# Adaptive LayerNorm, gated cumulative mixer and SwiGLU on one core: another order of work in the first microseconds

**Profile.** One profiled execution on the slowest core, in us unless ns is written; L12 is line 12 of the kernel. 1 busy time (PEld: TensorE's weight loads), 2 busy tenths in 40 slices (PEclk: granted clock), 3 DMA queues, 4 the chain that ended last, 5 costly groups with the idle time before them and its releaser, 6 DMA issues.

```text
span 644.6 us, 14257 instructions
## 1 busy us (share of the span) xinstructions
PE 637.5 (99%) x5117; PEld 619.2 (96%) x5117; DVE 515.4 (80%) x940; ACT 297.4 (46%) x687; POOL 305.7 (47%) x264
## 2 busy tenths in 40 slices
PE   8899999999999999999999999999999999999998
PEld 5799999999999999999999999999999999999997
DVE  6898888779787778878879786888878878586465
ACT  6866654353534525354353634435354353533222
POOL 4786854453545444354543535444354543434320
PEclk9999999999999999999999999999999999999999
DMA  8455023242312424132242312424132242213100
GB/s 318 159 152 140 1 63 104 74 125 63 94 47 84 106 74 118 32 101 67 74 122 73 97 38 74 111 73 122 39 100 57 57 106 57 60 32 74 43 22 21
DMA packets 48713, 54.34 MB, mean 84 GB/s; under 512 B 5568, under 2 KB 29952, under 8 KB 48672
## 3 DMA queue, kind: packets, MB, share of 16 engines
q1 hardware_dynamic: 48528, 53.74, 30.0%
q10 hardware_dynamic: 144, 0.13, 0.1%
HBM read 39.34 MB, written 14.52 MB: 84 GB/s over the span
## 4 chain that ended last, share of the span: by engine, by line
PE 95%; DVE 2%; POOL 1%; ACT 1%; issue 1%; POOLq 0%; DVEq 0%; ACTq 0%
PE bank L1517 18%; PE bank L1518 18%; PE bank L1519 18%; PE bank L1542 9%; PE bank L1543 9%; PE bank L1544 9%; PE bank L1620 3%; PE bank L1622 3%; PE bank L1621 3%; POOL a_lo L551 1%; PE bank L1737 1%; PE bank L1742 1%; PE bank L1600 1%; POOL w_lo L346 1%; DVE den L1252 1%
## 5 line engine op out<-in xcount | busy, mean ns | idle before, releaser
L551 POOL TENSOR_TENSOR a_lo<-act,a_hi 128x512 fp32r<-128x512 f32 x123 | 166.4, 1353 | 219.9 <-ACT a_hi L728 218.3
L728 ACT ACTIVATE a_hi<-act 128x512 fp32r<-128x512 f32 x127 | 80.2, 631 | 220.0 <-DVE act L1067 219.9
L1517 PE MATMUL bank<-yT_hi,w_hi 128*128 128x256 f32 x512 | 143.4, 280 | 1.1 <-DVE yT_lo L1215 1.1
L1518 PE MATMUL bank<-h2T_lo,w_hi 128*128 128x256 f32 x512 | 143.4, 280 | 0.0
L1519 PE MATMUL bank<-h2T_hi,w_lo 128*128 128x256 f32 x512 | 143.1, 279 | 0.0
L1517 PE MATMUL bank<-h2T_hi,w_hi 128*128 128x256 f32 x512 | 143.1, 279 | 0.0
L1518 PE MATMUL bank<-yT_lo,w_hi 128*128 128x256 f32 x512 | 142.9, 279 | 0.0
L1519 PE MATMUL bank<-yT_hi,w_lo 128*128 128x256 f32 x512 | 142.8, 279 | 0.0
L1542 PE MATMUL bank<-w_hi,a_hi 128*128 128x256 f32 x496 | 139.4, 281 | 0.3 <-POOL a_lo L551 0.2
L1543 PE MATMUL bank<-w_lo,a_hi 128*128 128x256 f32 x496 | 139.5, 281 | 0.0
L1544 PE MATMUL bank<-w_hi,a_lo 128*128 128x256 f32 x496 | 139.4, 281 | 0.0
(11 more groups left out here) (163 smaller groups left out, 1046.1 us busy)
## 6 DMA issues: line engine op xcount, KB each, us to landing
rows<-mod_rows SPq DMA_DIRECT2D x30, 256.0 KB, 3.8
stage<-weights SPq DMA_DIRECT2D x27, 256.0 KB, 5.0
h_blocks_dram<-stage SPq DMA_DIRECT2D x104, 64.0 KB, 1.8
stage<-h_blocks_dram SPq DMA_DIRECT2D x26, 256.0 KB, 3.2
hx<-x SPq DMA_DIRECT2D x16, 256.0 KB, 4.1
x_again<-x SPq DMA_DIRECT2D x16, 256.0 KB, 3.9
out<-x SPq DMA_DIRECT2D x15, 256.0 KB, 2.1
y_blocks_dram<-stage SPq DMA_DIRECT2D x52, 64.0 KB, 1.8
```

The costliest lines, as they stand in the source:

```text
L551: pool.tensor_tensor(a_lo[:, s, :], act[:, s % NACT, :], a_hi[:, s, :].bitcast(F32), ALU.subtract).then_inc(alo_ready, 1)
L728: se.activation(a_hi[:, s, :], act[:, s % NACT, :], ACT.Copy).then_inc(ahi_ready, 1)
L1517: pe.matmul(out, w_hi[:, c:c + P], hi, start=k == 0, stop=False)
L1518: pe.matmul(out, w_hi[:, c:c + P], lo, start=False, stop=False)
```

**Old kernel.**

- median of three runs: 648.45 us
- profiled execution, its own time: 646.36 us
- its span in the trace: 644.6 us
- TensorE busy: 637.5 us (99%)
- VectorE busy: 515.4 us (80%)
- GpSimd busy: 305.7 us (47%)
- ScalarE busy: 297.4 us (46%)
- mean granted TensorE clock: 0.999

**Reference program.**

```python
# x: 16 samples x 256 tokens x 256; c: 16 x 256; wmod: 256 x 1536
mod = (silu(c) @ wmod).reshape(16, 6, 1, 256)
sa, ca, ga, sb, cb, gb = (mod[:, k] for k in range(6))
ga, gb = (sign(g) * maximum(abs(g), 0.25) for g in (ga, gb))
h = layernorm(x) * (1 + ca) + sa
# mixer: qkv = rms(h) @ w_qkv.T; q = rms(q); k = rms(k); w = exp(k)
#        y = sigmoid(q) * cumsum(w * v) / (cumsum(w) + 1e-6), sums over the tokens
#        u, g = y @ w_swiglu.T (2 x 1024); result h + (u * silu(g)) @ w_out.T
x = x + ga * mixer(h)
h = layernorm(x) * (1 + cb) + sb
x = x + gb * ((silu(h @ w_gate.T) * (h @ w_up.T)) @ w_down.T)
```

**Patch.**

- The first row weights (wmod's parts for h) arrive in two halves around x of sample 0. TensorE makes the rows on all partitions for sample 0 alone, 4 products of 128 x 256 where 4 of 128 x 512 stood; sample 1 gets its rows later by one product of 128 x 512 with the row matrix of all samples (rows_ps).
- The row matrix (the first all_rows) comes ahead of A(0), not behind it. The q, k, v products of sample 0 are done by part: k and v first, then the gates' features, then q. A(1) and T_first follow behind q.
- The second LayerNorm's rows (the second all_rows) move behind Q of sample 1 and ahead of Y_first.
- GpSimd does fewer splits ahead of y (3 and 4, where 3 to 6 stood); split(10) and ln1_scale(2) move behind low(s_step(0, 0), 0). The orders on ScalarE, VectorE and the DMA queue change with it; one warm-up product is dropped.

```diff
-WARMUP = 8
+WARMUP = 7
...
-        c_rep = junk[:, :, :].rearrange("p k (e m) -> p k e m", e=2)
+        c_rep = junk[:, :, 0:P]
+        second = gb_out[0:NBATCH, P:2 * P]
...
+        rep_ps = [up_ps[0], up_ps[1]]
+        q_ps, rows_ps = acc_o, acc_d
...
-            return (mps[1], h2T_hi, h2T_lo) if isinstance(b, int) and b == 1 else (mps[0], hT_hi, hT_lo)
+            return (up_ps[1], h2T_hi, h2T_lo) if isinstance(b, int) and b == 1 else (mps[0], hT_hi, hT_lo)
...
-            def load_wrow(r):
-                sp.dma_start(wrow, wmod_dram[r]).then_inc(wrow_loaded[r], 16)
+            def load_wrow_half(k):
+                sp.dma_start(wrow[:, k, :], wmod_dram[0][:, k, :]).then_inc(wrow_half[k], 16)
...
-            load_wrow(0)
+            load_wrow_half(0)
             load_x(at(0))
-            chunks(0, 1, 2, 3, 4)
+            load_wrow_half(1)
+            chunks(0, 1, 2)
             load_x(at(1))
-            chunks(5)
             sp.dma_start(wgate, wmod_dram[2]).then_inc(wgate_loaded, 16)
-            chunks(6, 7, 8)
-            sp.wait_ge(h_done, TPB)
+            chunks(3, 4, 5, 6, 7, 8)
+            sp.wait_ge(mod_ps, 1)
+            sp.dma_start(wrow, wmod_dram[1]).then_inc(wrow_loaded, 16)
+            chunks(9, 10)
+            store_rows(0)
             load_x(at(2))
-            chunks(9)
-            sp.wait_ge(mod_ps, 1)
-            load_wrow(1)
-            chunks(10, 11)
-            store_rows(0)
+            chunks(11)
             load_x_again(0)
...
             ln1_scale(0)
-            pool.wait_ge(h_done, TPB)
-            split(3, 4)
+            rms_scale(at(0))
+            qk_scale_first(1, rk_ready)
             ln1_scale(1)
-            rms_scale(at(0))
-            split(5)
-            qk_scale_first(1, rk_ready)
-            split(6)
+            split(3)
+            pool.wait_ge(wwlo_ready, 1)
+            split(4)
             qk_scale_first(0, rqk_ready)
             kv_first()
+            split(5)
             rms_scale(at(1))
+            split(6)
+            qk_scale(1)
+            split(7, 8)
+            pool.wait_ge(ww_sum, 2)
+            split(9)
+            low(s_step(0, 0), 0)
+            split(10)
             ln1_scale(2)
-            pool.wait_ge(y_ready, 1)
-            split(7)
-            qk_scale(1)
-            split(8)
-            pool.wait_ge(ww_sum, 2)
-            split(9, 10)
-            low(s_step(0, 0), 0)
             split(11)
             low(s_step(0, 1), 1)
             split(12, 13)
...
-                rows = (rows1, rows2)[e]
-                se.wait_ge(rep_ps, e + 1)
-                se.activation(rows[:, D:2 * D], up_ps[e][:, D:2 * D], ACT.Copy, scale=0.5,
-                              bias=1.0).then_inc(rep_ready, 1)
-                se.activation(rows[:, 0:D], up_ps[e][:, 0:D], ACT.Copy, scale=0.5).then_inc(rep_ready, 1)
+                se.wait_ge(rep_made, e + 1)
+                se.activation(rows1[:, half(1 - e)], rep_ps[e][:, 0:D], ACT.Copy, scale=0.5,
+                              bias=1.0 - e).then_inc(rep_ready, 1)
...
+            def squares_first(s):
+                for t in range(TPB):
+                    if s:
+                        src = up_ps[t][:, half(1)]
+                        se.wait_ge(k_ps, t + 1)
+                        se.wait_ge(hsq_ready, TPB)
+                    else:
+                        src = q_ps[:, half(t)]
+                        se.wait_ge(qk_ps, TPB)
+                        se.wait_ge(sq_done, TPB)
+                    se.activation(junk[:, t, :], src, ACT.Square,
+                                  accum_out=qk_sq[:, t, s:s + 1]).then_inc(sq_done, 1)
...
-            split(0)
             rep_part(0)
-            split(1, 2)
+            rep_part(1)
+            split(0, 1, 2)
             hT_hi_part(at(0))
+            h_squares(at(0))
             split(3)
-            rep_part(1)
+            squares_first(1)
             split(4)
-            h_squares(at(0))
-            rows_part(0)
-            split(5)
-            qk_squares(at(0), 0, 0)
-            split(6)
-            h_squares(at(1), [0])
-            qk_squares(at(0), 1, 1, (1, 0))
-            hT_hi_part(at(1))
             exp_first()
             ww_hi_first()
+            hT_hi_part(at(1))
+            squares_first(0)
+            split(5)
+            kv_first()
             tanh_q_first()
-            h_squares(at(1), [1])
-            kv_first()
-            rms_prep(at(1))
-            rows_part(1)
+            gate_first()
+            h_squares(at(1))
             qk_part(at(1), 0, 0)
-            split(7)
-            qk_squares(at(1), 1, 1, (0,))
+            split(6)
             yT_hi_first()
             v_out_part(at(1), 0, 0)
-            qk_squares(at(1), 1, 1, (1,))
-            qk_out_part(at(1), 1, 1)
+            qk_part(at(1), 1, 1)
             v_out_part(at(1), 1, 1)
-            split(8)
+            split(7)
             exp_part(at(1))
             tanh_s(0, 0)
+            rows_part()
+            split(8)
             split(9)
...
+                elif b:
+                    ve.wait_ge(rows_made, 1)
...
-            def qk_args_first():
+            def qk_args_first(s):
                 ve.wait_ge(ems_ready, 2)
-                for s, f in ((1, 1.0), (0, 4.0)):
-                    ve.wait_ge(sq_done, 2 * TPB - s)
-                    ve.scalar_tensor_tensor(out=qk_arg[:, :, s], in0=qk_sq[:, :, s], scalar=f / D,
-                                            in1=ems[:, 0, :, s], op0=ALU.mult, op1=ALU.add).then_inc(arg_ready, 1)
+                ve.wait_ge(sq_done, TPB if s else 2 * TPB)
+                ve.scalar_tensor_tensor(out=qk_arg[:, :, s], in0=qk_sq[:, :, s], scalar=(4.0, 1.0)[s] / D,
+                                        in1=ems[:, 0, :, s], op0=ALU.mult, op1=ALU.add).then_inc(arg_ready, 1)
+            def rows_first():
+                ve.wait_ge(mod_ps, 1)
+                for k in range(2):
+                    ve.tensor_scalar(rows_sb[0][:, half(k)], acc_o[0:NBATCH, half(k)], 0.5, float(k),
+                                     ALU.mult, ALU.add).then_inc(row_step, 1)
...
-                    out=c_rep[:, k, :, :], in0=c_th[:, k, 0:2].unsqueeze(2).to_broadcast([P, 2, P]),
-                    scalar=1.0, in1=c_sb[:, k, 0:2].unsqueeze(2).to_broadcast([P, 2, P]),
+                    out=c_rep[:, k, :], in0=c_th[:, k, 0:1].to_broadcast([P, P]),
+                    scalar=1.0, in1=c_sb[:, k, 0:1].to_broadcast([P, P]),
...
+            ve.tensor_copy(second, ident[0:NBATCH, 1:2].to_broadcast([NBATCH, P])).then_inc(cst_ready, 1)
+            ve.wait_ge(cst_ready, 2)
             ln1_stats(at(0))
-            split(0)
-            ln1_h(at(0), rows1)
-            split(1, 2)
+            ln1_scaled(at(0), rows1)
+            ln1_shifted(at(0), rows1)
+            split(0, 1)
             hT_lo_part(at(0))
-            ln1_stats(at(1))
+            split(2)
+            rows_first()
             rms_prep(at(0))
-            ln1_h(at(1), rows2)
-            ln1_bn(at(2))
-            qk_args_first()
-            ln1_var(at(2))
+            ln1_bn(at(1))
+            qk_args_first(1)
+            ln1_var(at(1))
+            ln1_scaled(at(1), rows_ps)
+            wv_first()
+            ln1_shifted(at(1), rows_ps)
+            ww_lo_first()
             hT_lo_part(at(1))
-            wv_first()
-            ww_lo_first()
+            qk_args_first(0)
             ww_sum_part(at(0))
             y_first()
+            rms_prep(at(1))
+            ln1_bn(at(2))
             yT_lo_first()
             gate_sign()
+            ln1_var(at(2))
+            gate_rows()
             qk_args(at(1))
-            gate_rows()
             wv_part(at(1))
...
+            def Q_first(q_alone):
+                dst = {1: [up_ps[t][:, half(1)] for t in range(TPB)], 2: [gt_ps[t][:, half(0)] for t in range(TPB)],
+                       0: [q_ps[:, half(t)] for t in range(TPB)]}
+                def terms(part, t, tokens, weights, fs, start=False, stop=False):
+                    for f in fs:
+                        c = QKV0 + (f * 3 + part) * D
+                        last = pe.matmul(dst[part][t], tokens[:, f, t * P:(t + 1) * P], weights[:, c:c + D],
+                                         start=start and f == 0, stop=stop and f == KD - 1)
+                    return last
+                if q_alone:
+                    pe.wait_ge(row_step, 2)
+                    for t in range(TPB):
+                        terms(0, t, hT_hi, w_hi, range(KD), start=True)
+                        terms(0, t, hT_lo, w_hi, range(KD))
+                        terms(0, t, hT_hi, w_lo, range(KD), stop=True).then_inc(qk_ps, 1)
+                    return
+                pe.wait_ge(hThi_ready, 1)
+                pe.wait_ge(rep_ready, 2)
+                pe.wait_ge(whi_ready, NCH_QKV)
+                pe.wait_ge(wlo_ready, 2)
+                for t in range(TPB):
```

(123 more changed lines are left out.)

**Outcome.** The edit hardly moved the run time (+0.35%).

| | before | after |
|---|---|---|
| median, ten runs each, side by side | 648.4 us (646.38 to 648.77) | 650.04 us (649.05 to 651.21) |
| ratio after to before | | 1.0035, 95% interval 1.0023 to 1.0047 |
| profiled execution, its own time | 646.36 us | 650.14 us |
| its span in the trace | 644.6 us | 648.4 us |
| mean granted TensorE clock of it | 0.999 | 0.997 |

A forecast was written before the change was run, and what follows sets the result against it. The prediction took TensorE, busy 99% of the span, as the bound, so only the fill could count. An earlier first low part (-0.8 us) and a longer GpSimd chain (+2.0) gave +1.2 on 648.4: 649.6 us, 8 in 10 for 647.4 to 651.0.

The forecast's parts named there:

- Only the fill counts: Whole kernel: TensorE is busy 99% of the span, so only the fill's length matters; TensorE is full from there on.
- The first products start near 10 us instead of 12: Start of the fill: sample 0's q, k and v products were to start near 10 us instead of 12.
- The row products: Head of the fill on TensorE: 3.72 us for two samples was to become 1.86 us.
- The mixer's first expansion: S(0, 0) on TensorE in the fill: was to start near 27.2 us instead of 28.5, 1.3 us earlier.
- The first low part starts at 35.2 us: low(0, 0) on GpSimd, late in the fill: was to start at about 35.2 us, only 0.8 us earlier.
- The stretch from the first to the fourth low part: GpSimd, low(0, 0) to the end of low(0, 3): two added operations, 1.30 and 0.69 us, make it 12.1 us.
- The wait for chunk 11: TensorE at the end of the fill: S(0, 3), which needs chunk 11, was to wait as well; no size given.
- The sum: Whole kernel: -0.8 + 2.0 = +1.2 us on 648.4, giving 649.6 us.
- The way to the other side: Rival: sample 1's scales early, low(0, 0) at about 33.5 us, TensorE keeps up to 1.3 us, 647.2 us; no own chance.

**Why the prediction was right on the total and wrong on half of its terms.**

The main cause of the measured slowdown is on GpSimd: one split and one small scale of sample 2 were moved behind the first low part of the activations, into a stretch where GpSimd has no idle time and TensorE waits at its end. From the first low part to the end of the fourth were 10.07 us before and 12.12 us after the change. Moving these two operations alone, in the kernel before, made it take 649.5 us beside 647.82 (ratio 1.0038, 1.0025 to 1.0051) and its span 1.9 us longer, about as much as the full change (ratio 1.0035, 1.0023 to 1.0047), with the same waits of TensorE at the tail. Putting them back in the changed kernel is no cure, though: the change also has two splits (5 and 6) behind y that stood ahead of it, so GpSimd has no idle time left just ahead of the first low part, which then starts 1.4 us later. By the medians 0.3 to 0.5 us came back, within the noise.

Point by point:

- **Only the fill counts, and nothing behind it gives the loss back.** Right: the last contraction of sample 0 started 3.6 us later (49.87 instead of 46.23), and the span grew by 3.8.
- **The first products start near 10 us instead of 12.** Nearly: 10.71 instead of 12.08, a gain of 1.4 us (10.16 to 11.38 in the traces of the variants). The row products, forecast at 1.86 us, took 3.10, because the second half of their weights was waited for, and the high part of h came 0.2 us late.
- **The mixer's first expansion starts at 27.2 us, 1.3 us earlier.** Wrong: 29.74, 1.2 us later. Two things were missed. First, TensorE's granted clock fell to 0.5 of full speed from about 17.2 to 20.6 us, 0.5 us behind a stretch of products with 16 rows and with 16 columns (3 us together). With the gates' features put behind q the clock stayed at 1.0 in all ten executions, everything behind came 1.8 us earlier (0.55 us of it from an earlier start of that execution), and the kernel took 648.41 us instead of 650.04. Second, the second all_rows (the second LayerNorm's rows, 1.89 us) stands ahead of y's transposes and ended at 27.6 us, when y had been there since 26.9; even with the full clock the expansion started at 27.94.
- **The first low part starts at 35.2 us, 0.8 us earlier.** Wrong: 37.61, 1.6 us later, and still 35.81 with the full clock. This is the step that failed most: with the full clock the reciprocals began 1.8 us earlier than before, and only 0.2 us was left at the first low part. The forecast let 0.5 us of its lead go on this path; 1.6 us went, nearly all of it before GpSimd made the scales of sample 1 (28.93 us, against 29.06 in the kernel before). VectorE had more in its list there, with a 128 x 2 operation that took 1.24 us beside a split on GpSimd instead of 0.16. But with that work taken off VectorE's path the first low part came only 0.25 us earlier: TensorE's all_rows and ScalarE's squares stood behind it. ScalarE's rows and two splits ahead of the high part of sample 1's sums come behind that point, and held this part for 0.4 us (its input was there at 34.35, it started at 34.79); nothing was run with them alone.
- **The stretch from the first to the fourth low part grows by 2.0 us to 12.1.** Right: 12.12, and 12.1 as well when the two operations were moved in the kernel before. The wait for chunk 11, which the prediction named without a price, came too: 0.9 us.
- **The sum, +1.2 us to 649.6.** The median went up by 1.6, to 650.04, but the terms do not stand for what they say. They were read from a profiled execution of 646.36 us with the full clock and added to a median of 648.4 us. The kernel before lost the clock in 22 of 47 executions, at a cost of about 1.7 us (648.5 against 646.8), and the changed one in nine of ten. No trace shows where the kernel before loses it. So the median before already held a loss of the size that the changed kernel has in nearly every execution, while the term for it in the sum was nothing; in the traces the first low part came 1.6 us later and not 0.8 us earlier. That the total is only 0.4 us off is luck in this respect. At the full clock on both sides the terms were -0.2 + 2.0 = +1.8 us, against 1.8 us for the last contraction of sample 0 and 2.0 us for the span. A reader who had taken the profiled 646.36 as the base would have forecast 647.6 and been 2.5 us low.
- **The way to the other side, a first low part at 33.5 us and 647.2 us.** It did not happen, and no run came near: the earliest start seen was 35.56.

What stays open: putting the two operations back in the changed kernel did not recover the 2 us. With the gates' features behind q it took 647.89 us with them put back and 648.41 without: the stretch fell to 10.0 us, but the first low part moved about 1.4 us later, as the change also leaves a pair of splits (5 and 6) for the time behind y, where ScalarE, VectorE and GpSimd are all nearly full. No run of the changed kernel has both the old order and these two splits ahead of y, so that they are the rest of the loss is argued and not shown. Whether the early start would pay with them done in GpSimd's idle times before 21 us (5.2 and 2.3 us long) wasn't tried; ScalarE's parts of these chunks, which they need, would have to come earlier too (they start at 21.2 and 26.4 us). Which of the two kinds of narrow products lets the clock fall wasn't separated either.

**What to carry to other kernels.**

When a fill is made shorter at its head, follow every engine's list to the point where the stream no longer waits, and count operations there: what is moved behind the last idle time of the engine that ends the fill costs its full length, whatever was gained ahead of it. Moving it back helps only as far as there is idle time ahead of that point. Before adding terms to a median, look at the clock of the profiled execution and at the spread of the runs: a trace of the quicker kind and a median of the slower kind do not add up. And before crediting an edit with an earlier time in a trace, look whether the trace was early already ahead of what the edit touches. Where products of few rows or columns stand in a row on TensorE, check the granted clock of the stretch right behind them; here full ones put between them kept it up.

**What the runs showed of the hardware.**

- The granted clock fell while TensorE was shown busy all the time (3.00 of 3.00 us from 14 to 17 us, clock 1.00; then 0.60, 0.50, 0.50, 0.69 in the four following microseconds). What it did before was a product with 16 rows (1.12 us) and then the gates' features, with 16 columns (16 records, 1.96 us). With twelve products of 128 x 256 between the two, the clock stayed at 1.00, in all thirty executions of the three kernels that have this order (0.999 or more on the mean). In the old order the mean clock stayed up now and then (in one of ten executions of the changed kernel), and in the kernel before 3.7 us of products with 16 columns and with 16 rows of output left it at 1.00 in the profiled execution, so the row of narrow products is what came before the fall here, and no rule that it must follow. The Trainium skill, page "TensorE: Matmul & The Clock Gate", section "What's actually happening", says that the clock is set by how busy TensorE has been and knows two levels. The levels agree with the rows here; a busy share of 1.00 in the profile did not keep the upper one.
- An operation of VectorE on two elements per partition stood still for a whole split on GpSimd (1.24 us instead of 0.16), and three splits in a row took 4.74 us instead of 3.9 beside VectorE's work. Two products of 128 x 256 on VectorE took 2.40 us beside three splits, 1.30 beside the end of one, and 0.75 when they started as a split ended. A duration read where an engine had its neighbour to itself holds only there.
